# Expert result rows fetched plainly and added by GpSimd, with a new order of GpSimd's work and small moves in the routing entry and the recurrence

**Profiler page.** How to read it: one execution, slowest core, us unless ns; L and a number is a source line. 1 busy time by engine, 2 the same in 40 slices (tenths; PEclk the granted TensorE clock), 3 DMA queues, 4 the chain that set the end, 5 groups by cost and what they waited for, 6 DMA issues and landing times.

```text
span 715.0 us, 15986 instructions
## 1 busy us (share of the span) xinstructions
PE 600.5 (84%) x5894; PEld 504.1 (70%) x5894; DVE 380.9 (53%) x997; ACT 321.2 (45%) x945; POOL 267.9 (37%) x479
## 2 busy tenths in 40 slices
PE   6899876599999585919069989899999999998993
PEld 2687764499998463707047767679999999855882
DVE  4799657544543675427069996822333333352452
ACT  1899842056664254606138875632333333310220
POOL 3747612444422454743718211000004043305673
PEclk9999987699999857657659995995999999988997
DMA  6802010022221233112113300000000010041110
GB/s 196 263 20 67 18 44 8 23 59 69 64 58 35 62 93 61 43 22 68 22 41 98 69 10 6 2 1 1 1 9 22 8 24 12 13 95 49 58 52 21
DMA packets 45181, 33.74 MB, mean 47 GB/s; under 512 B 7775, under 2 KB 41057, under 8 KB 44850
## 3 DMA queue, kind: packets, MB, share of 16 engines
q1 hardware_dynamic: 38354, 24.84, 12.4%
q0 software_dynamic: 6752, 7.88, 5.3%
HBM read 24.39 MB, written 9.10 MB: 47 GB/s over the span
## 4 chain that ended last, share of the span: by engine, by line
PE 63%; DVE 15%; issue 7%; POOL 6%; DMA 4%; ACT 3%; POOLq 0%; DVEq 0%; ACTq 0%; SPq 0%
PE SC L1170 7%; PE SC L964 5%; PE MI L798 5%; PE PT L788 5%; PE PT L982 4%; POOL X L577 3%; PE SC L779 3%; DMA X<-y_rows,slots 3%; PE SC L1273 3%; PE SC L1132 2%; PE SC L1083 2%; PE PT L1138 2%; PE SC L1088 2%; PE SC L1093 2%; PE PT L903 2%
## 5 line engine op out<-in xcount | busy, mean ns | idle before, releaser
L798 PEld LDWEIGHTS MI<-vblk,PTs 128*64 128x64 f32 x1536 | 54.9, 151 | 12.8 <-issue 2.9
L798 PE MATMUL MI<-vblk,PTs 128*64 128x18 f32 x1536 | 59.4, 222 | 4.6 <-ACT big L1360 1.7
L788 PE MATMUL PT<-ident,sc 128*128 128x128 f32 x384 | 61.0, 310 | 0.0
L473 POOL TENSOR_TENSOR mean<-st 128x4 f32<-128x4 f32 (+2 forms) x9 | 3.7, 413 | 150.5 <-DVE st L1912 146.9
L559 POOL DMA_INDIRECT wu<-x_rows,fetch x38 | 38.0, 1000 | 55.8 <-PE PT L953 32.7
L1340 ACT ACTIVATE vblk<-PJ 64x64 f32<-64x64 f32 x192 | 42.9, 223 | 34.4 <-PE MI L798 19.4
L1350 ACT ACTIVATE PTs<-PT 128x512 f32<-128x512 f32 x96 | 53.1, 595 | 9.1 <-PE PT L788 7.5
L1170 PE MATMUL SC<-Hall,lw 128*128 128x32 f32 x378 | 55.1, 284 | 1.3 <-DVE Hall L1944 1.2
L1170 PEld LDWEIGHTS SC<-Hall,lw 128*128 128x128 f32 x378 | 50.2, 202 | 7.7 <-DVE Hall L1944 5.9
L1937 DVE SCALAR_TENSOR_TENSOR ab<-th 128x64 f32<-128x64 f32 x64 | 14.7, 229 | 75.7 <-ACT th L1518 75.7
L1518 ACT ACTIVATE th<-SC 128x96 f32<-128x96 f32 x64 | 16.1, 251 | 85.9 <-PE SC L1170 84.9
(11 more groups left out here) (360 smaller groups left out, 1601.5 us busy)
## 6 DMA issues: line engine op xcount, KB each, us to landing
y_rows<-wg SPq DMA_DIRECT2D x38, 64.0 KB
kvs<-in_ctxT SPq DMA_DIRECT2D x32, 64.0 KB, 1.9
w1s<-in_e1w SPq DMA_DIRECT2D x8, 256.0 KB
w2s<-in_e1w SPq DMA_DIRECT2D x8, 256.0 KB
wg<-in_wg SPq DMA_DIRECT2D x1, 1408.0 KB, 5.9
wu<-in_wu SPq DMA_DIRECT2D x1, 1408.0 KB, 8.7
wd<-in_wd SPq DMA_DIRECT2D x2, 512.0 KB, 7.2
x_rows<-wg SPq DMA_DIRECT2D x4, 256.0 KB, 3.5
```

Source lines behind the costliest of these rows:

```text
L788: last = pe.transpose(PT[:, h, c * P:c * P + P], sc[p][:, 8 * h + 2 * c:8 * h + 2 * c + 2, :], ident[:, :])
L798: last = pe.matmul(MI[S * b:S * b + S, 18 * c:18 * c + 18], PTs[p][:, c, S * b:S * b + S], vblk[v][:, c, b, :, :], start=True, stop=True)
```

**Timings so far.**

| | before |
|---|---|
| time, median of 3 | 708.97 us |
| time, lowest and highest | 708.14 and 717.68 us |
| the profiled execution: its own time, its span | 716.91 us, 715.0 us |
| granted clock, mean over the span | 0.865 |
| PE busy | 600.5 us (84%) |
| DVE busy | 380.9 us (53%) |
| ACT busy | 321.2 us (45%) |
| POOL busy | 267.9 us (37%) |

**Reference program.**

```python
def _L0_ffn_ref(x, ...):            # 7 routed experts, two per token, and a shared one
    probs = jax.nn.sigmoid(x @ Wr * routing_bias)
    scores, idx = jax.lax.top_k(probs, 2)
    scores = scores / scores.sum(-1, keepdims=True)
    combined = sum over e of _expert(xf, gate[e], up[e], down[e]) * weights[:, e:e+1]
    return _expert(x, shared_gate, shared_up, shared_down) + combined

def _L1_xattn_ref(x, memory, ...):  # two attentions, then a recurrence, then a dense layer
    c = _mha(x, src_bias, memory, ...) + _mha(x, tgt_bias, x, ...)
    def step(carry, xt):            # 64 steps
        i, j, f, o = split(concat([xt, h]) @ w + b)
        new_c = sigmoid(f) * c + sigmoid(i) * tanh(j)
        new_h = sigmoid(o) * tanh(new_c)
    return relu(hiddens @ ffn_w1 + ffn_b1) @ ffn_w2 + ffn_b2

x = x + _L0_xattn_ref(_layernorm(x), ctx, ctx, ...)
x = x + _L0_ffn_ref(_layernorm(x), ...)
x = x + _L1_xattn_ref(_layernorm(x), ctx, mask, ...)
x = x + _L1_ffn_ref(_layernorm(x), ...)   # 8 experts, one per token, with a capacity
```

**Modification.**

- Gathered results: all 32 gathers (two for each tile) are plain and go into SBUF (`y_in`, now 16 tiles' worth in two regions). For tiles 3 to 15 GpSimd adds them to `X` with two tensor operations for each group (`add_y`); VectorE still adds tiles 0 to 2.
- Order: gathers are put between GpSimd's tile copies ahead of the group's use, the statistics of the last three groups move to steps 5, 10 and 15, and a few constants that would lie under the new buffer are loaded later. VectorE's work around the first tiles changes order.
- Entry: VectorE writes rows 4 to 11 instead of 4 to 7 and ScalarE rows 12 to 15; the splits of the turned rows for token groups 1 to 3 move from GpSimd to VectorE (two of them into the block loop); ScalarE works out the values of the token table beside VectorE's comparisons; TensorE has 12 more filling matmuls before its rows and 30 instead of 12 before the table's.
- ScalarE runs one exponential on a small tile before the second layer's attention.
- Recurrence: VectorE's wait on `o_done` in each step is dropped; the wait on `tc_done`, which ScalarE signals later, stays.

```diff
...
 FILLED = [(0, 1), (1, 3), (3, 5), (5, 8), (8, 12), (12, NT)]
-STATS_AT = {1: 2, 4: 3, 7: 4, 11: 5}
+STATS_AT = {1: 2, 5: 3, 10: 4, 15: 5}
 GATE = [0, 2, 1, 3]
...
 y_out = [gone_g[:, NT * D + i * D:NT * D + i * D + D] for i in range(RING_Y)]
-y_in = gone_g[:, 0:6 * D].rearrange("p (i d) -> p i d", i=6)
+y_in = [w[:, 0:16 * D].rearrange("p (i c d) -> p i c d", i=8, c=TOPK) for w in (gone_g, gone_u)]
 x_in = [gone_u[:, i * XR:i * XR + XR] for i in range(RING_X)]
...
     x_out = x_rows.rearrange("(i p) d -> p i d", p=P)
-    for g, (name, count) in enumerate((("ln_xn", GRP + 1), ("ln_xn", GRP + 2), ("act_rows", 1), ("act_rows", 2))):
+    for g, (name, count) in enumerate((("ln_xn", GRP + 1), ("ln_xn", GRP + 2), ("ln_xn", GRP + 3), ("act_rows", 1))):
         sp.wait_ge(s[name], count)
...
     sp.wait_ge(s["down_done"], GRP)
-    sp.wait_ge(s["ln_stats"], 2 * NT + 3)
-    for dst, src in ((b2r[:, :, :], "b2r"), (earlier[:, :], "earlier"), (sums, "sums"), (base, "base"),
-                     (limit, "limit"),
-                     (lanes, "lanes"), (blocks, "blocks")):
-        sp.dma_start(dst, io[src]).then_inc(s["b2r_loaded"], 16)
     ctx_again(2)
...
         expert_weights(e)
+    ctx_again(E1 + 2)
     sp.wait_ge(s["ln_stats"], 3 * NT)
     sp.dma_start(x_mid.rearrange("(i p) d -> p i d", p=P), X[:, :, :]).then_inc(s["x_mid_stored"], 16)
-    ctx_again(E1 + 2)
+    for dst, src in ((b2r[:, :, :], "b2r"), (earlier[:, :], "earlier"), (sums, "sums"), (base, "base"),
+                     (limit, "limit"),
+                     (lanes, "lanes"), (blocks, "blocks")):
+        sp.dma_start(dst, io[src]).then_inc(s["b2r_loaded"], 16)
     ctx_again(E1 + 3)
...
         resid2(e)
-    for q in range(1, GRP):
-        pool.wait_ge(s["hi_kept"], q)
-        pool.tensor_tensor(*(a[:, q * 512:q * 512 + 512] for a in (xP[1], xnT, xP[0])), ALU.subtract
-                           ).then_inc(s["x_split"], 1)
-
     def fetch_rows(b):
...
-    def fetch_y(c, i, dst, group):
-        pool.indirect_dma_start(dst, None, y_rows,
-                                bass.IndirectOffsetOnAxis(ap=slots[:, c * NT + i:c * NT + i + 1], axis=0),
-                                bounds_check=NB * P - 1, oob_is_err=False).then_inc(y_fetched[group % 3], 16)
-
-    def add_y(c, group):
-        for i in range(*FILLED[group]):
-            pool.indirect_dma_start(X[:, i, :], None, y_rows,
+    def fetch_y(i):
+        group = max(g for g, (lo, _) in enumerate(FILLED) if lo <= i)
+        if group >= 3 and i == FILLED[group][0]:
+            pool.wait_ge(y_fetched[group % 3], y_before(group))
+        for c in range(TOPK):
+            pool.indirect_dma_start(y_in[i // 8][:, i % 8, c, :], None, y_rows,
                                     bass.IndirectOffsetOnAxis(ap=slots[:, c * NT + i:c * NT + i + 1], axis=0),
-                                    bounds_check=NB * P - 1, oob_is_err=True, compute_op=ALU.add
-                                    ).then_inc(y_fetched[group % 3], 16)
-
-    def add_first(group):
+                                    bounds_check=NB * P - 1, oob_is_err=False).then_inc(y_fetched[group % 3], 16)
+
+    def add_y(group):
+        lo, hi = FILLED[group]
+        pool.wait_ge(y_fetched[group % 3], y_before(group) + 32 * (hi - lo))
         pool.wait_ge(s["acc_done"], 2 if group < 4 else GRP)
-        add_y(0, group)
-
-    def add_second(group):
-        lo, hi = FILLED[group]
-        pool.wait_ge(y_fetched[group % 3], y_before(group) + 16 * (hi - lo))
-        add_y(1, group)
+        y = y_in[lo // 8][:, lo % 8:lo % 8 + hi - lo, :, :]
+        link(pool.tensor_tensor(X[:, lo:hi, :], X[:, lo:hi, :], y[:, :, 0, :], ALU.add))
+        pool.tensor_tensor(X[:, lo:hi, :], X[:, lo:hi, :], y[:, :, 1, :], ALU.add).then_inc(s["x_filled"], 1)
...
         pool.wait_ge(y_stored[r], y_all_stored(r))
-    for i in range(3):
-        for c in range(TOPK):
-            fetch_y(c, i, y_in[:, 2 * i + c, :], 0 if i == 0 else 1)
-    add_first(2)
+    for i in range(4):
+        fetch_y(i)
     kv_copy(0)
-    add_second(2)
+    fetch_y(4)
+    fetch_y(5)
+    add_y(2)
+    tile(0, 0)
+    fetch_y(6)
+    third_rows(2)
+    tile(1, 1)
     pool.wait_ge(s["down_done"], GRP)
     pool.memset(bias_parts, 0.0)
-    tile(0, 0)
-    third_rows(2)
-    tile(1, 1)
-    add_first(3)
+    fetch_y(7)
+    add_y(3)
     tile(2, 0)
-    add_second(3)
+    fetch_y(8)
+    third_rows(3)
     tile(3, 1)
-    third_rows(3)
-    add_first(4)
+    for i in range(9, 12):
+        fetch_y(i)
     tile(4, 0)
-    add_second(4)
+    add_y(4)
+    fetch_y(12)
     tile(5, 1)
     third_rows(4)
-    add_first(5)
     tile(6, 0)
-    add_second(5)
+    for i in range(13, NT):
+        fetch_y(i)
     tile(7, 1)
+    add_y(5)
+    tile(8, 0)
     third_rows(5)
-    tile(8, 0)
     pool.wait_ge(s["late_w_loaded"], 16 * (N_LATE + 1))
...
-        if m < GRP + 2:
+        if m < GRP + 3:
             pe.wait_ge(s["ln_xn"], m + 1)
         else:
-            pe.wait_ge(s["act_rows"], m - GRP - 1)
+            pe.wait_ge(s["act_rows"], 1)
         if m < GRP:
...
     shared_out(0)
+    keep_warm(PT[:, 0, :], 12)
     rows_turned(GRP + 1, PT[:, 0, :])
...
     pe.wait_ge(s["acc_done"], 1)
-    keep_warm(PT[:, 1, :], 12)
-    pe.wait_ge(s["parts_ready"], 1)
-    for k in range(TOPK * NT):
-        if k % 8 == 0:
-            pe.wait_ge(s["lanes_ready"], k // 8 + 1)
-        last = pe.matmul(MI[:, 0:2 * NB], at_slot[:, k, :], token_parts[:, :, k, :], start=(k == 0),
-                         stop=(k == TOPK * NT - 1))
+    keep_warm(PT[:, 1, :], 30)
+    for i in range(NT):
+        if i % 4 == 0:
+            pe.wait_ge(s["lanes_ready"], i // 4 + 1)
+            pe.wait_ge(s["parts_ready"], i // 4 + 1)
+        for k in (i, NT + i):
+            last = pe.matmul(MI[:, 0:2 * NB], at_slot[:, k, :], token_parts[:, :, k, :], start=(k == 0),
+                             stop=(k == TOPK * NT - 1))
     last.then_inc(s["token_summed"], 1)
...
     act.wait_ge(s["nmr_ready"], 1)
-    for i in range(8, NT):
+    for i in range(12, NT):
         last = act.activation(XN2[:, i, :], X[:, i, :], ACT.Identity, bias=nw[:, i:i + 1],
                               scale=rstd[:, i:i + 1])
-        if i % 4 == 3:
-            last.then_inc(s["act_rows"], 1)
+    last.then_inc(s["act_rows"], 1)
     for m, bank in ((GRP + 2, MI[:, :]), (GRP + 3, PT[:, 0, :])):
...
     act.activation(rs[0][:, 0:1], warm[:, 0:1], ACT.Exp)
-    act.wait_ge(s["ln_evacuated"], GRP + 2)
-    act.activation(xP[0][:, 512:1024], xnT[:, 512:1024], ACT.Copy).then_inc(s["hi_kept"], 1)
     route_exp(0, NT, 2)
+    act.wait_ge(s["hi_kept"], 1)
     for o in (1024, 1536):
...
         shared_silu(u)
+    act.wait_ge(s["picked_ready"], 2)
+    act.activation(token_parts[:, 0, :, :], hot_block, ACT.Copy, scale=part_no)
+    for i in range(NT):
+        last = act.activation(token_parts[:, 1, :, :].rearrange("p (c i) b -> p c i b", c=TOPK)[:, :, i, :],
+                              hot_block.rearrange("p (c i) b -> p c i b", c=TOPK)[:, :, i, :],
+                              ACT.Copy, scale=float(i * P))
+        if i % 4 == 3:
+            last.then_inc(s["parts_ready"], 1)
...
             act.activation(xnT[:, 0:P], MI[:, 0:P], ACT.Copy).then_inc(s["row3_kept"], 1)
+    act.activation(rs[0][:, 0:1], warm[:, 0:1], ACT.Exp)
     q_copy(1, NU0, 0)
...
     dve.wait_ge(s["tables_ready"], 1)
-    for i in range(4, 8):
+    for i in range(4, 12):
         last = dve.tensor_scalar(XN2[:, i, :], X[:, i, :], mean[:, i:i + 1], rstd[:, i:i + 1],
                                  ALU.subtract, ALU.mult)
-    last.then_inc(s["ln_xn"], 1)
-    acc(0)
+        if i % 4 == 3:
+            last.then_inc(s["ln_xn"], 1)
     dve.wait_ge(s["ln_transposed"], GRP + 2)
     dve.tensor_copy(xnT[:, 512:1024], PT[:, 0, :]).then_inc(s["ln_evacuated"], 1)
+    acc(0)
+    dve.wait_ge(s["ln_evacuated"], GRP + 2)
+    dve.tensor_copy(xP[0][:, 512:1024], xnT[:, 512:1024]).then_inc(s["hi_kept"], 1)
+    dve.wait_ge(s["hi_kept"], 1)
+    dve.tensor_tensor(*(a[:, 512:1024] for a in (xP[1], xnT, xP[0])), ALU.subtract).then_inc(s["x_split"], 1)
     dve.wait_ge(s["logits_done"], GRP)
...
     rlink(dve.scalar_tensor_tensor(left, picks[:, 0, :, :], -4.0, pr, ALU.mult, ALU.add))
+    shared_h(3)
     best(left, v3, 1)
...
     dve.sem_inc(s["picked_ready"], 1)
-    shared_h(3)
     rlink(dve.tensor_tensor(v2[:, :], v1[:, :], v3[:, :], ALU.add))
...
     rlink(dve.tensor_scalar(blk_f, blk_f, WHOLE, None, ALU.subtract))
-    rlink(dve.tensor_tensor(hot_block, blk_f.unsqueeze(2).broadcast_to([P, TOPK * NT, NB]),
-                            lane_no[:, 0:NB].unsqueeze(1).broadcast_to([P, TOPK * NT, NB]), ALU.is_equal))
+    dve.tensor_tensor(hot_block, blk_f.unsqueeze(2).broadcast_to([P, TOPK * NT, NB]),
+                      lane_no[:, 0:NB].unsqueeze(1).broadcast_to([P, TOPK * NT, NB]), ALU.is_equal
+                      ).then_inc(s["picked_ready"], 1)
```

(39 more changed lines are left out.)

**After the run.** The edit saved 9.2% of the run time.

| | before | after |
|---|---|---|
| time, median of 4 | 713.33 us | 658.05 us |
| time, lowest and highest | 708.14 and 733.12 us | 642.77 and 672.63 us |
| ratio, 95% interval | | 0.9081 (0.8885 to 0.9276) |
| the profiled execution: its own time, its span | 716.91 us, 715.0 us | 642.77 us, 641.0 us |
| granted clock, mean over the span | 0.865 | 0.934 |

The changed kernel is faster by about 9%. The ratio compares only the executions within 1.5% of each kernel's fastest (642.77 us and a fifth one of 649.57 us after, three before); by the medians of four it is 0.92. Its times spread from 642.77 to 672.63 us, and the longer ones have a lower granted clock (0.885 at 672.63 us, 0.934 at 642.77 us), so the two profiled spans are a better guide to where the time went than to how much there is of it.

A forecast was written before the change was run, and what follows sets the result against it. The prediction took GpSimd's chain of adding gathers in the second layer's attention, not its steady work, to bound the kernel. It summed 709 - 59 (attention) - 3 (entry) + 1 (blocks) = 648 us, between 634 and 668.

The forecast's parts named there:

- excess in the attention: Second layer's attention: 15 intervals between target steps take 204.3 us where 131 us should do, 73 us too much.
- the chain: Second layer's attention: GpSimd's adding gathers, one waiting on another, hold the kernel; VectorE waits three times, 49.2 us in all.
- the dear, adding gathers: Attention, GpSimd: an adding gather costs 1.56 us, a plain one 0.99 without waiting for its partner's landing or X.
- what stays: Attention: hand-overs at each group, 2 to 4 us at two, some 5 around the first, low clock; about 14 us.
- the dropped wait: Recurrence: dropping VectorE's wait gives nothing, as the wait that stays ends later.
- the entry: Entry: gives about 3 us, since the token table's values leave VectorE's chain.
- the step named: Entry: the token table's values leave VectorE's chain, given as the reason for about 3 us.
- The blocks: Expert blocks: lose at most 1 us to two splits.
- an attention term: Second layer's attention: gives back 73 - 14 = 59 us.

The follow-up runs named there:

- the run with both parts put back: Changed kernel with adding gathers in GpSimd's old order and statistics at steps 1, 4, 7 and 11 again; 696.15 us, ratio to before 0.9732.

**Why the prediction was right, and which of its terms were off.**

**The main cause.** The changed kernel takes 0.908 of the time before (0.889 to 0.928). Most of it is the second layer's attention, 204.3 us before and 147.3 after from its first to its last target step, and there it is the order of GpSimd's work with the steps at which the statistics are taken. With the new order but the old adding gathers, the distance was 160.6 us; with the old order but the new plain gathers 189.9; with both old 201.5. So the order, together with the steps of the statistics, is worth 40.9 us alone and the plain gathers alone 11.6. One execution stands behind each distance, and kernels with the same attention differed by 4 to 5 us through the clock, so the ranking holds and the 11.6 is rough. VectorE's waits for gathered rows tell the same: 49.4 us with both old, 41.8 with plain gathers alone, 12.0 with the order alone, 2.6 with both.

**Right: what bound the kernel.** The prediction read 73 us of excess in the attention from 15 intervals that should take 8.75 us each, and expected 59 us of it back. The traces show 57.0. The steady part of it kept its pace: 8.74 us after the change too, with VectorE busy for 8.29 of them. The excess was not the chain alone, though. VectorE's waits are 49.2 of the 73 us and 46.6 of the 57.0 gained; the rest is mainly a low granted clock between the waits. The intervals from the fourth to the fifth target step and from the sixth to the seventh hold no wait and took 11.6 us each, and 9.0 and 8.8 after; the first of them before and after (stretch, us, busy us of PE, PEld, DVE, ACT, POOL with counts, granted clock, DMA share, GB/s):

```profile
318.94:330.52 11.58, 10.30 (x102) 7.65 (x103) 8.44 (x11) 4.72 (x11) 0.00 (x0) 0.50 0.18 53
```

```profile
278.65:287.61 8.96, 8.15 (x143) 6.33 (x144) 8.35 (x12) 7.33 (x20) 7.35 (x10) 1.00 0.37 103
```

The prediction counted this share into what the chain costs and gave no reason that it would go with the waits.

**Off: why the chain was long.** The prediction put the dear, adding gathers (1.56 us against 0.99) first and said that taking their landings off the path is what pays. That alone gave 11.6 us. The old order was a loop: GpSimd waited up to 16 us for a turned tile before it wrote a group's rows, began the next group's gathers only after that, and VectorE stood still for these gathers, so that the next turned tile came late again. In the kernel before:

```profile
331.23 0.29 POOL L605 COPY kvs<-xnT 128x128 f32<-128x128 f32 x1 [15.96 <-ACT xnT L1493]
...
342.20 1.67 POOL L577 DMA_INDIRECT X<-y_rows,slots  x1 [0.17 <-issue]
...
360.82 0.87 DVE L1601 BATCH_NORM_STATS2 st<-X 128x6 f32<-128x128 f32 x4 [22.75 <-DMA X<-y_rows,slots]
```

From the statistics of tiles 8 to 11 to the sums of tiles 12 to 15 it took 43.9 us (316.9 to 360.8), with the new order and adding gathers 28.4 us (299.4 to 327.7), and in the changed kernel 26.2 us (292.6 to 318.8), while VectorE asked for these sums 21.2, 22.6 and 24.8 us after those statistics. In the changed kernel none of GpSimd's copies from 250 to 320 us stands idle for a turned tile. In the kernel with plain gathers in the old order the loop still held VectorE for 18.6 us at a time.

Which half of the new order cuts the loop is open. By the code, most gathers of the last two groups (tiles 9 to 11 and 13 to 15) stand behind the rows of the group before in both kernels, and only those of tiles 8 and 12 moved ahead of them. The tile for which GpSimd stood idle for 16.0 us is turned at step 8 in both: behind the statistics of step 7 before, ahead of those of step 10 after. So the later statistics alone may have cut the loop; this is argued from the code, and no run moved them alone.

**Off in its kind: what stays.** The prediction allowed 14 us for hand-overs at the four groups and a little low clock; 147.3 less 15 times 8.75 leaves 16.1. But VectorE's waits on GpSimd's sums are only 2.6 us, and three of the intervals, 11.6, 13.5 and 11.5 us, lie at a granted clock of 0.57, 0.62 and 0.70, together 10.3 us over the pace. In the first two of them TensorE is busy all the time, so there it is the clock that is paid. The last two groups are late, by 1.2 and 1.4 us. Behind the later one TensorE stood idle as well, and its granted clock fell to 0.50 at about 324 us, so that the third of these intervals follows a hand-over after all:

```profile
323.90 0.47 PE L799 MATMUL MI<-ident,on 128*128 128x128 f32 x1 [1.68 <-DVE on L1659]
```

**Missed: the dropped wait.** The step said that VectorE's wait on ScalarE's output gate costs nothing, as the wait that stays ends later. Put back alone into the changed kernel it made four recurrence steps 8.96 us instead of 8.67, and dropped alone from the kernel before it made them 8.67 instead of 8.96. A step's result then starts 0.07 us sooner behind ScalarE's last function, over 64 steps 4.5 to 4.8 us. The timelines of before and after at the same place of the step show it in the idle time ahead of that instruction:

```profile
518.23 0.19 DVE L1944 SCALAR_TENSOR_TENSOR Hall<-to,tc 128x32 f32<-128x32 f32 x1 [0.36 <-ACT tc L1524]
```

```profile
454.82 0.19 DVE L1953 SCALAR_TENSOR_TENSOR Hall<-to,tc 128x32 f32<-128x32 f32 x1 [0.30 <-ACT tc L1528]
```

The output gate had ended at 517.72 us, 0.4 us before the function that VectorE waited for anyway (518.12), so the dropped wait had been met. How the two waits are taken no trace shows; that the second one costs 0.07 us on this path is measured both ways.

**Undersized: the entry.** Predicted 3 us, measured 6.2 to the first block's weights, and 7.1 from the first normalised row (99.9 and 100.9 us) on. By the starts in the two timelines: the routing's first operation comes 2.6 us sooner after that row; from there to the matrix of both picks 0.8 us, though it now holds one more product of the shared expert; from there to the block counts 1.5 us, since that product no longer stands ahead of the ranks; and 2.0 us for the token table's values, which was the step named. The rest of the chain, 6.5 us from the first comparison to the fetch list, is the same. No run took these parts one by one. The 2.6 us lie for the most part at TensorE's clock: the 24 routing matmuls took 5.1 us before at a granted clock of 0.50 and 3.0 us after at 1.00. The sixteen later ones, before and after:

```profile
105.22 3.42 PE L744 MATMUL PJ<-wr,xnT 128*128 128x8 f32 x16
```

```profile
105.04 1.91 PE L739 MATMUL PJ<-wr,xnT 128*128 128x8 f32 x16
```

Before, TensorE had been idle for 3.19 us ahead of the rows; after, the added filling matmuls run there and 0.60 us are left. That they kept the clock up is likely and not shown, as no run took them out. Another part is GpSimd's subtractions, which left this place. In the kernel before, while two of them ran, one of VectorE's small products took 1.24 us:

```profile
110.44 2.55 POOL L555 TENSOR_TENSOR xP<-xnT,xP 128x512 fp32r<-128x512 f32 x2 [1.00 <-ACT xP L1440]
...
111.88 1.24 DVE L1746 TENSOR_TENSOR r<-r,small 128x112 f32<-128x112 f32 x1
```

and the same one after the change 0.27 us:

```profile
109.70 0.27 DVE L1755 TENSOR_TENSOR r<-r,small 128x112 f32<-128x112 f32 x1
```

The Trainium skill, page "SBUF — State Buffer", section "Who interferes with whom", says that a VectorE instruction with two SBUF inputs contends with a GpSimd instruction that reads SBUF. The trace agrees with it: both inputs of the product are in SBUF, and it took 0.97 us more and ended as GpSimd's second subtraction did (113.12 and about 113.0 us).

**The blocks.** Up to 1 us was allowed for two splits in VectorE's block loop; the 38 blocks took 78.3 us before and after.

**The sum.** 59 + 3 - 1 = 61 us were forecast. The two profiled spans differ by 74.0, the two medians of four by 55.3, and the means of the executions that the ratio compares (711.6 and 646.2) by 65.4. Beyond the terms above there are 5 us of clock in the profiled attention before, and 5.7 us in its recurrence (10.3 less 4.6), which ran eight steps at a low clock. Without these two, the profiles give 52 for the attention, 6.2 for the entry, 4.6 for the wait and 2.4 between the last block and the first target step, less 1.9 elsewhere, or 63 us: that this comes within about 2 us of the forecast is partly luck, as an attention term some 7 us too large met terms for the entry, the wait and the first tiles that were 10 us too small. The eight steps:

```profile
484.25:497.84 13.59, 13.59 (x67) 13.59 (x66) 3.78 (x16) 3.21 (x16) 0.00 (x0) 0.50 0.01 2
497.84:508.45 10.61, 10.61 (x77) 10.18 (x76) 2.73 (x14) 3.34 (x17) 0.00 (x0) 0.84 0.00 0
```

Those eight steps took 24.2 us and in the changed kernel 17.3. Whether this stretch hangs on the dropped wait is open. It was in both profiles with the wait (the kernel before, and the changed one with the wait put back) and in one of five without it (the one with plain gathers in the old order, where it was longer).

**What to carry to other kernels.**

When an engine waits for gathers that another engine issues in program order, first see what stands ahead of the gathers on that queue: if it waits for the very steps that the gathers hold up, it is a loop, and breaking it by the order of the queue and by the step at which the results are asked for pays more than making each gather cheaper (40.9 against 11.6 us here). Count the distance between equal steps and compare it with the undisturbed pace; it gave the size of the gain (59 us forecast, 57.0 in the two profiles, some 5 of them clock), but the excess holds low-clock time beside the waits. In a short chain that repeats 64 times, take out each wait that another one already covers.

**What the runs showed of the hardware.**

- A second wait, on a semaphore that had already been met, cost VectorE 0.07 us in each recurrence step, shown by dropping it (8.96 to 8.67 us for four steps) and by putting it back (8.67 to 8.96).
- A stretch at a granted clock of 0.50 (the lower level, 1.2 GHz) cost the recurrence 4.6 us over four steps (13.59 against 8.96 with the same wait at 1.00), and came after TensorE had been busy for 7.81 of 9.00 us at 0.99. Of seven profiled executions three had it and four, in which TensorE had been busy for 7.76 of 8.79 us at 1.00, had not.
- An adding gather took GpSimd 1.58 us in the run with both parts put back and a plain one 1.01 to 1.07 us in the changed kernel (means), and still the order counted for more.
